# First loads of a fused transformer stack: three inputs as one array, and one whole weight quarter

## The edit

The conditioning (transposed, 64x8), the norm weight (64x256) and the transposed x of block 0 (128x512) are put into one array of 128 rows of 776 floats, with rows 64 to 127 of its first 264 columns zero. It is loaded by one transfer, first in SyncE's queue, into space that the value products of tiles 2 and 3 take later. The first up quarter is loaded by one transfer of 512 KB instead of two of 256 KB, still first in ScalarE's queue. The conditioning matmuls on TensorE and the scaling on VectorE now wait for the same transfer. The matmuls that make the other conditioning rows read the norm weight from the new place, which makes one of the four into two.

```diff
-                sp.dma_start(condw_in[:, 0:NB + D], cond_w[:, 0:NB + D]).then_inc(cond_in_ld, 16)
-                load_x_t(0)
+                sp.dma_start(first[:, :], first_in).then_inc(first_ld, 16)
                 load_x(0)
                 for q in range(1, QUARTERS):
                     load_up(q)
                 sp.dma_start(small[:, :], consts).then_inc(small_ld, 16)
-                load_x_t(1)
+                sp.dma_start(hb[1][:, :, :], x_turned).then_inc(xt_ld, 16)
                 load_x(1)
-                sp.dma_start(condw_in[:, NB + D:NB + 8 * D], cond_w[:, NB + D:NB + 8 * D]).then_inc(condw_ld, 16)
+                sp.dma_start(condw_in[:, :], cond_w).then_inc(condw_ld, 16)
...
-                act.dma_start(up_in(0, 0), w_up[0][:, 0:512]).then_inc(up_first_ld, 16)
-                act.dma_start(up_in(0, 1), w_up[0][:, 512:1024]).then_inc(up_ld[0], 16)
+                act.dma_start(slot_of(0)[:, 0:1024], w_up[0]).then_inc(up_ld[0], 16)
...
                 def up_high(q, c):
-                    if q == c == 0:
-                        act.wait_ge(up_first_ld, 16)
-                    else:
-                        act.wait_ge(up_ld[q], 16)
+                    act.wait_ge(up_ld[q], 16)
...
                 def a_scale(t):
-                    if t % 2 == 0:
-                        dve.wait_ge(xt_ld[t // 2], 16)
+                    if t == 0:
+                        dve.wait_ge(first_ld, 16)
+                    if t == 2:
+                        dve.wait_ge(xt_ld, 16)
...
-                    for j in range(4):
-                        ins = pe.matmul(bank_s[32 * j:32 * (j + 1), :], cond2[0:C, :], condw_in[:, NB + j * 512:NB + (j + 1) * 512],
+                    pe.matmul(bank_s[0:32, 0:D], cond2[0:C, :], norm_in, start=True, stop=True)
+                    pe.matmul(bank_s[0:32, D:2 * D], cond2[0:C, :], condw_in[:, 0:D], start=True, stop=True)
+                    for j in range(1, 4):
+                        ins = pe.matmul(bank_s[32 * j:32 * (j + 1), :], cond2[0:C, :], condw_in[:, j * 512 - D:(j + 1) * 512 - D],
                                         start=True, stop=True)
...
-                pe.wait_ge(cond_in_ld, 16)
+                pe.wait_ge(first_ld, 16)
                 for c in range(DC):
-                    ins = pe.matmul(ct0_ps[:, c], condw_in[:, NB + c * P:NB + (c + 1) * P], condw_in[:, 0:NB], start=True, stop=True)
+                    ins = pe.matmul(ct0_ps[:, c], norm_in[:, c * P:(c + 1) * P], cond_in, start=True, stop=True)
```

More of the change, by code:

```diff
@@ L82, with build @@
 QUERY, KEY, VALUE = range(3)
-def build(nc, x, x_turned, consts, cond_w, w_up, w_down, w_attn, w_ffn, w_hyper, w_base, out):
+def build(nc, x, x_turned, first_in, consts, cond_w, w_up, w_down, w_attn, w_ffn, w_hyper, w_base, out):
     adapter = nc.dram_tensor("adapter_weights", (2 * NB, HYPER), F32, kind="Internal").ap()
@@ L154, in build @@
              ("part_max", [P, TILES, QUARTERS], F32), ("abs_sum", [P, 2], F32),
-             *((n, [P, 1], F32) for n in ("w_scale", "w_rec")), ("condw_in", [C, NB + 8 * D], F32),
+             *((n, [P, 1], F32) for n in ("w_scale", "w_rec")), ("condw_in", [C, 7 * D], F32),
              ("gelu", [P, 3, QW], F32), ("prod_01", [P, 2, FF], F32),
@@ L159, in build @@
             [("wc_hi", [P, 3, PIECE], F32R), ("wc_lo", [P, 3, PIECE], F32R)])
-        (km0, prod_23), (act_hi, act_lo) = shared(
-            "km_pad", [("km0", [P, 4, DC * BS, L], F32), ("prod_23", [P, 2, FF], F32)],
+        (first,), (km0, prod_23), (act_hi, act_lo) = shared(
+            "km_pad", [("first", [P, NB + D + DC * BT], F32)],
+            [("km0", [P, 4, DC * BS, L], F32), ("prod_23", [P, 2, FF], F32)],
             [(n, [P, FC, BT], F32R) for n in ("act_hi", "act_lo")])
@@ L171, in build @@
         prod = [prod_01[:, 0], prod_01[:, 1], prod_23[:, 0], prod_23[:, 1]]
+        cond_in, norm_in = first[0:C, 0:NB], first[0:C, NB:NB + D]
+        x_t_in = [first[:, NB + D:].rearrange("p (c t) -> p c t", c=DC), hb[1][:, :, :]]
         a_h = [h[:, :, i * P:(i + 1) * P] for i in range(2)]
@@ L202, in build @@
         o_ps = [bank[:, :].rearrange("p (w c s l) -> p w c s l", w=2, c=DC, s=2) for bank in (bank_o, bank_u1)]
-        cond_in_ld, condw_ld, small_ld, base_ld, wb_ld = (
-            sem(n) for n in ("cond_in_ld", "condw_ld", "small_ld", "base_ld", "wb_ld"))
+        condw_ld, small_ld, base_ld, wb_ld = (
+            sem(n) for n in ("condw_ld", "small_ld", "base_ld", "wb_ld"))
         x_ld = [sem(f"x_ld{g}") for g in range(BLOCKS)]
-        xt_ld = [sem(f"xt_ld{g}") for g in range(BLOCKS)]
-        up_first_ld = sem("up_first_ld")
+        first_ld, xt_ld = sem("first_ld"), sem("xt_ld")
         up_ld = [sem(f"up_ld{q}") for q in range(QUARTERS)]
@@ L314, in load_x @@
                     sp.dma_start(X[:, 2 * g:2 * g + 2], x[g]).then_inc(x_ld[g], 16)
-                def load_x_t(g):
-                    sp.dma_start(hb[g][:, :, :], x_turned[g]).then_inc(xt_ld[g], 16)
                 def load_up(q):
                     sp.dma_start(slot_of(q // 2)[:, (q % 2) * 1024:(q % 2 + 1) * 1024], w_up[q]).then_inc(up_ld[q], 16)
-                sp.dma_start(condw_in[:, 0:NB + D], cond_w[:, 0:NB + D]).then_inc(cond_in_ld, 16)
-                load_x_t(0)
+                sp.dma_start(first[:, :], first_in).then_inc(first_ld, 16)
                 load_x(0)
@@ L735, in a_scale @@
                     dve.tensor_tensor(a_h[t % 2].rearrange("p c (b l) -> p c b l", l=L),
-                                      hb[t // 2][:, :, (t % 2) * P:(t % 2 + 1) * P].rearrange("p c (b l) -> p c b l", l=L),
+                                      x_t_in[t // 2][:, :, (t % 2) * P:(t % 2 + 1) * P].rearrange("p c (b l) -> p c b l", l=L),
                                       CT[:, C_NORM, :, 2 * t:2 * t + 2].unsqueeze(3).to_broadcast([P, DC, 2, L]),
@@ L1438 @@
     i = {k: np.asarray(v) for k, v in inputs.items()}
-    cond_w = np.concatenate([i["L0_cond_norm_w"], i["L1_cond_attn_gamma_w"], i["L1_cond_attn_beta_w"],
+    norm_w = i["L0_cond_norm_w"]
+    cond_w = np.concatenate([i["L1_cond_attn_gamma_w"], i["L1_cond_attn_beta_w"],
                              i["L1_cond_attn_alpha_w"], i["L1_cond_ffn_gamma_w"], i["L1_cond_ffn_beta_w"],
@@ L1460 @@
     shared = {
-        "w_up": w_up, "w_down": chunked(i["L0_cond_down_w"].T).reshape(P, -1),
+        "cond_w": cond_w, "w_up": w_up, "w_down": chunked(i["L0_cond_down_w"].T).reshape(P, -1),
         "w_attn": w_attn, "w_ffn": w_ffn, "w_hyper": w_hyper, "w_base": w_base,
@@ L1473 @@
         small[:, 32:43], small[:, 43:49] = vectors, masks
+        turned = tokens.reshape(BLOCKS, BT, DC, P).transpose(0, 3, 2, 1)
+        first = np.zeros((P, NB + D + DC * BT), np.float32)
+        first[0:C, 0:NB], first[0:C, NB:NB + D] = cond_t, norm_w.T
+        first[:, NB + D:] = turned[0].reshape(P, DC * BT)
         in_maps.append({"x": np.ascontiguousarray(tokens.transpose(0, 2, 1, 3)),
-                        "x_turned": np.ascontiguousarray(tokens.reshape(BLOCKS, BT, DC, P).transpose(0, 3, 2, 1)),
-                        "consts": small, "cond_w": np.ascontiguousarray(np.concatenate([cond_t, cond_w], 1)), **shared})
-    names = ["x", "x_turned", "consts", "cond_w", "w_up", "w_down", "w_attn", "w_ffn", "w_hyper", "w_base"]
+                        "x_turned": np.ascontiguousarray(turned[1]), "first_in": first, "consts": small, **shared})
+    names = ["x", "x_turned", "first_in", "consts", "cond_w", "w_up", "w_down", "w_attn", "w_ffn", "w_hyper", "w_base"]
     nc = bacc.Bacc("TRN2", target_bir_lowering=False, num_devices=1)
```

## The program it belongs to

```python
# x [64, 64, 256], cond [64, 64]; layer 0 of four (L1: attention + SwiGLU, L2: layer norm, L3: hyper-network adapter)
scale = cond @ norm_w.T + 1.0
ms = jnp.mean(x * x, axis=-1, keepdims=True)
h = x * (scale[:, None, :] * jax.lax.rsqrt(ms + EPS))
u = h @ up_w.T                                   # up_w [2048, 256]
val, gate = jnp.split(u, 2, axis=-1)
h = val * jax.nn.gelu(gate, approximate=False)
y = act_quant(h) @ weight_quant(down_w).T
return y + x
```

## Where the time went without the edit

| what | value |
|---|---|
| time, median of 3 runs | 158.5 us (158.4 to 159.56) |
| the profiled execution's own time | 158.99 us |
| its span, slowest core (5) | 157.1 us |
| spans of the other cores | 154.3 to 155.7 us |
| mean granted clock, core 5 / each other core | 0.946 / 0.978 |
| busy PE / DVE / ACT / POOL on core 5 | 86% / 58% / 51% / 34% |
| share of the chain that ended last: PE / DMA / DVE / ACT | 58% / 17% / 10% / 7% |
| of it, the DMA of the transposed x | 4% |

### Profiler output for the unedited kernel

The page is one execution under the profiler, slowest core; times in us unless marked ns, Lnnn a source line. Parts: engine busy times, 40 slices in busy tenths (PEclk is TensorE's granted clock), DMA queues, the critical chain, the costliest instruction groups (busy, mean ns, idle before and its releaser), DMA issues.

```text
span 157.1 us, 2945 instructions; the slowest of 8 cores (154.3 to 157.1 us)
## 1 busy us (share of the span) xinstructions
PE 135.0 (86%) x1128; PEld 99.5 (63%) x1128; DVE 91.6 (58%) x177; ACT 79.7 (51%) x162; POOL 53.8 (34%) x65
## 2 busy tenths in 40 slices
PE   7649997999979994926999999879999999997862
PEld 2237755757628742511885566557999898996651
DVE  0064687698695258760199567387367397733520
ACT  3174567674528799517337653565343424343341
POOL 3034658000200006936560000203325158998200
PEclk9955999999999999585799999999999999999999
DMA  5899999976878999978378999960379000000021
GB/s 118 199 315 260 184 419 340 298 269 225 267 152 242 282 348 305 234 260 309 73 263 234 307 399 300 349 223 8 63 173 360 9 0 2 4 0 0 0 71 67
DMA packets 9006, 31.15 MB, mean 198 GB/s; under 512 B 1312, under 2 KB 3936, under 8 KB 6304
## 3 DMA queue, kind: packets, MB, share of 16 engines
q1 hardware_dynamic: 8704, 30.44, 63.2%
q10 hardware_dynamic: 288, 0.52, 1.4%
HBM read 28.34 MB, written 2.62 MB: 197 GB/s over the span
## 4 chain that ended last, share of the span: by engine, by line
PE 58%; DMA 17%; DVE 10%; ACT 7%; issue 4%; POOL 1%; POOLq 0%; SPq 0%; DVEq 0%; ACTq 0%
DMA ring<-w_ffn 8%; PE bank_u L75 8%; PE bank_h L1094 8%; PE bank_u L76 7%; PE bank_u L77 7%; DMA ring<-w_hyper 5%; DMA hb<-x_turned 4%; PE bank_g L1208 2%; DVE km L874 2%; PE bank_p L75 2%; PE bank_p L77 2%; PE bank_p L76 2%; PE bank_u L1114 2%; PE bank_t L1101 2%; ACT wd_q L502 1%
## 5 line engine op out<-in xcount | busy, mean ns | idle before, releaser
L1094 PE MATMUL bank_h<-ring,small 128*32 128x512 f32 x128 | 18.4, 649 | 7.9 <-DMA ring<-w_hyper 4.8
L444 POOL TENSOR_TENSOR act_lo<-act_f,act_hi 128x256 fp32r<-128x256 f32 x16 | 11.8, 736 | 21.4 <-ACT act_hi L677 21.4
L391 POOL TENSOR_SCALAR mean_sq<-sumsq 128x2 f32<-128x2 f32 x6 | 1.1, 191 | 51.0 <-ACT xn L477 50.4
L437 POOL TENSOR_TENSOR wc_lo<-ring,wc_hi 128x1024 fp32r<-128x1024 f32 x6 | 14.2, 2394 | 6.2 <-ACT wc_hi L528 6.1
L75 PE MATMUL bank_u<-wa_hi,a_hi 128*128 128x512 f32 x22 | 10.4, 474 | 3.8 <-ACT a_hi L488 3.8
L520 ACT ACTIVATE hy_out<-bank_h 128x512 f32<-128x512 f32 x16 | 9.5, 595 | 4.9 <-PE bank_h L1094 4.8
L611 ACT ACTIVATE prob<-prob 128x512 f32<-128x512 f32 x8 | 5.0, 627 | 13.5 <-DVE prob L885 13.5
L677 ACT ACTIVATE act_hi<-act_f 128x256 fp32r<-128x256 f32 x16 | 6.7, 419 | 8.9 <-DVE act_f L953 8.9
L874 DVE TENSOR_SCALAR km<-k_raw,small 128x512 f32<-128x512 f32 x8 | 5.4, 744 | 9.8 <-ACT k_raw L599 9.8
L75 PE MATMUL bank_u<-h_hi,wc_hi 128*128 128x256 f32 x32 | 9.3, 292 | 1.1 <-ACT h_hi L532 0.9
L76 PE MATMUL bank_u<-wa_lo,a_hi 128*128 128x512 f32 x22 | 9.6, 438 | 0.0
(11 more groups left out here) (195 smaller groups left out, 386.2 us busy)
## 6 DMA issues: line engine op xcount, KB each, us to landing
ring<-w_hyper SPq DMA_DIRECT2D x16, 1024.0 KB, 9.1
ring<-w_ffn SPq DMA_DIRECT2D x3, 1024.0 KB, 7.8
adapter_weights<-hy_out SPq DMA_DIRECT2D x32, 64.0 KB, 5.8
ring<-w_up SPq DMA_DIRECT2D x3, 512.0 KB, 9.5
ring<-w_down SPq DMA_DIRECT2D x1, 1024.0 KB, 15.1
wb<-w_attn SPq DMA_DIRECT2D x1, 1024.0 KB, 18.4
wd<-adapter_weights SPq DMA_DIRECT2D x2, 512.0 KB, 6.6
wu<-adapter_weights SPq DMA_DIRECT2D x2, 512.0 KB, 7.7
```

The source lines that it names most:

```text
L437: pool.tensor_tensor(wc_lo[:, i, cols], slot_of(FFN_PIECE[i])[:, cols], wc_hi[:, i, cols].bitcast(F32), ALU.subtract).then_inc(ffn_lo_made, 1)
L444: pool.tensor_tensor(act_lo[:, m], act_f[:, m % 2], act_hi[:, m].bitcast(F32), ALU.subtract).then_inc(act_lo_made, 1)
L1094: ins = pe.matmul(bank_h[32 * j:32 * (j + 1), :], cond2[:, :], slot_of(HYPER_PIECE[k])[:, j * 512:(j + 1) * 512], start=True, stop=True)
```

## Timing with the edit

The edit saved 0.66% of the run time.

The changed kernel takes 158.32 us (median of 20 executions) beside 159.49 us for the kernel before (20 executions on the same chip); the ratio is 0.9934, with a 95% interval of 0.9905 to 0.9963. That is 0.7% faster: small, and outside the noise. In some executions of either kernel the cores of a die ran 10 us and more longer at a granted clock near 0.82; the ratios leave those executions out, mean spans leave those dies out, and means over the cores of a trace leave those cores out.

What follows compares the result with a forecast made beforehand. The first 10 us were taken as bound by loads. The slowest core gains 2.1 us at the front, some lost in later waits; the next slowest core then leaves about 1 us, giving 157.5 us, range 156.3 to 159.0.

Steps and rivals of the forecast that it cites:

- The joint array lands at 6.0 us on core 5, once 776 KB have moved in equal shares: First loads, core 5: the 388 KB transfer, sharing equally with the 512 KB one, lands at about 6.0 us.
- Conditioning and warm-up take 3.36 us behind the landing: TensorE's start: 3.36 us as on core 0, so core 5's first up matmul comes at 9.4 us, 0.7 us earlier.
- the forecast microsecond: Start of core 0, which gets its loads earlier: it was to start about a microsecond later with the change.
- The clock holds, which spares 1.4 us: First up matmuls: TensorE's long gap is split in two, sparing about seven matmuls of 0.20 us, 1.4 us.
- The slowest core gains and the next one then sets the end: Whole span: core 5 gains 2.1 us at the front, some lost later; the next slowest, 155.7 us, sets the end.
- about 1 us is left: Whole kernel: the gain expected to remain once the next slowest core sets the end, about 1 us.
- The strongest other side: First loads: landing at 7.5 us or later, TensorE idle over 3 us, low clock everywhere, about 160.3 us; slower 0.11.

## Looking back

### Why the prediction was right in its size and wrong in its way

**The outcome and its cause.** The change made the kernel 0.7% faster (ratio 0.9934), and the mean span of a core 0.7 to 0.85 us shorter. The cause, as far as the runs show it, is that the first loads go out as fewer and larger transfers. The joint array alone took 0.993 of the time before (mean span 0.64 us less), the whole quarter alone 0.994 (0.56 us less), and four more tiny transfers in the changed kernel took 0.52 ± 0.18 us of the gain away. At some 0.13 us each, the two that the change saves are an estimated 0.26 us of the 0.8. An earlier start of TensorE isn't seen: its first up matmul starts at a mean of 9.58 us before and 9.68 us after, the difference having an error of 0.28 us. With the transfers of before and only the conditioning matmuls held back until the transposed x had landed, the mean span rose by 0.64 us; with the transfers of before and the first two only exchanged it fell by no more than 0.16 ± 0.23 us. Fewer slow matmuls at the head may be another part: 6.8 instead of 8.4 up matmuls run at 0.43 instead of 0.23 us, an estimate of 0.3 us with an error of 0.24 us. A last 0.1 us is at the end of the span. What gives the rest, and by what way fewer transfers become time, stays open. In the traces most of the difference stands in the attention and hyper-network stage (60.58 to 60.09 us, two standard errors), but that stage is as short (60.0 to 60.1 us) with the conditioning held back, with the loads exchanged and with four more transfers, kernels that lack all or most of the gain.

**The time.** Forecast were 157.5 us, with 156.3 to 159.0 us, about 1 us of gain and most likely a change within 1%. Measured were 158.32 us; the kernel before, forecast from 158.5 us, came out at 159.49 us in the same measurement, so the gain is about 1.1 us. The sum came near by luck: most of its steps failed, and they cancel.

**The joint array lands at 6.0 us on core 5, once 776 KB have moved in equal shares.** It landed at 7.65 us on that core, and at a mean of 6.7 us over the cores. The bytes were as forecast (808 KB moved in 6 us there), and the shares nearly so: 0.38 MB in SyncE's queue and 0.43 MB in ScalarE's. What failed is the step from bytes moved to the landing. The array is spread over sixteen DMA engines, and on this core its sixteen parts were complete at times from 4.95 to 7.65 us, five of them by 6.0 us. When the last was, SyncE's queue had moved 0.74 MB, so the transfers behind the array were already under way while a part of it was still missing. The Trainium skill, in "DMA: Bandwidth & Descriptors", section "Queues, rings and completion order", says that a DMA engine takes turns between the queues packet by packet. The nearly equal bytes don't speak against that, and no run here varied the row length alone.

**Conditioning and warm-up take 3.36 us behind the landing.** From conditioning to the first up matmul it is 2.65 to 3.1 us in the changed kernel, on all but one of 22 cores. The 3.36 us of core 0 before held another wait: its transposed x landed at 6.32 us, and on that kernel the first up matmul follows that landing by 1.9 us wherever x is the last to come. Together with the landing at 6.7 us the 2.9 us in the mean give a first up matmul at 9.7 us, no earlier than before. The load gained a microsecond (7.7 to 6.7 us), and all of it went into the conditioning matmuls and the warm-up, which had been hidden behind the load. On core 5 the first up matmul came at 10.76 us and not at 9.4 us, on core 0 at 8.95 us and so 0.7 us later than before, near the forecast microsecond.

**The clock holds, which spares 1.4 us.** It failed. In the profile of the changed kernel four of eight cores have a granted clock of 0.50 (1.2 GHz) from 10 to 14 us, against one before; over all traces it is six of 22 cores against two of 16. Most other cores show 1.00 there, but they had not reached full pace at all by then or only late: core 5 of the changed kernel ran its conditioning matmuls in 1.02 us and its warm-up in 2.32 us, and its first up matmuls at the slow pace until 12.6 us. It had four slow up matmuls against eleven before, just the seven that were forecast, but not because a clock held. Splitting the idle time of TensorE into up to 3.7 us before the conditioning matmuls and up to 0.9 us behind the warm-up did not keep the clock up. In the mean over the cores the slow up matmuls fell from 8.4 to 6.8, an estimate of 0.3 us at 0.20 us each, where 1.4 us stood in the sum. Warming up for longer brought them to 3.5 without a gain in the span that can be told from noise. The Trainium skill, in "TensorE: Matmul & The Clock Gate", section "What's actually happening", says that the number of matmuls at the low rate differs between executions of one kernel. The traces agree: a mean of 6.4 in one trace of the kernel before and of 10.4 in the other, with 1 to 13 on single cores.

**The slowest core gains and the next one then sets the end.** This came from one trace in which core 5 was late. In a second trace of the kernel before it is core 7 that is late, and the mean over all cores fell by 0.7 to 0.85 us, nearly as much as the time of the slowest. So "about 1 us is left" was near the measured size for a wrong reason.

**The strongest other side,** the array landing at 7.5 us or later with the low clock on all cores, happened in part on single cores. In the first trace the array landed at 7.84 and 7.65 us on two of eight cores and at 7.36 us on a third, and TensorE idled 3.1 to 3.5 us there. These three had 4 to 7 slow up matmuls, fewer than the 12 or 13 of the four cores with the clock at 0.50, which had idled only 1.4 to 2.6 us. So in this trace the longer idle time did not go with the lower clock.

### What to carry to other kernels

When a load is made to land earlier, look at what was hidden behind it: here a microsecond of landing was paid straight back by a 1 us matmul group and a warm-up that had been free. Join small transfers at the head of a saturated load stream, since each one also delays the issue of all behind it. And when the time is the slowest of eight cores that start by luck, judge a change of half a percent by the mean span of many executions, not by one pair of traces.

### What the runs showed of the hardware

- **A queue's share changed with the form of its transfers.** In ScalarE's queue the first up quarter as two transfers (rows of 2 KB) was complete at a mean of 6.5 to 6.7 us; as one transfer (rows of 4 KB), with SyncE's queue as before, at 5.3 us, while the conditioning input (rows of 1 KB) in SyncE's queue slipped from 5.0 to 6.5 us. Beside the joint array (rows of 3.1 KB) the two halves were complete at 8.9 us and the whole quarter at 7.1 to 7.3 us, with the array at 6.7 us both times. The number of transfers and the row length changed together, so it isn't shown which of the two does it.
- **The parts of one transfer land far apart.** On core 5 of the changed kernel the sixteen parts of a 388 KB transfer were complete from 4.95 to 7.65 us, while its queue had moved 0.74 MB.
- **A granted clock of 1.00 in the first windows can be a stretch without a grant.** On 14 of 16 cores of the kernel before the first grant is at 9.2 to 16.6 us, and up matmuls ahead of it follow each other at 0.43 us, not at the 0.23 us of full pace.
- **A transfer of 4 KB costs its queue 0.45 us of issue** (0.89 us for two on SyncE), and with a backlog behind it about 0.13 us of the whole span (0.52 ± 0.18 us for four, two in each queue).
- **Most stages repeat to within 0.2 us from core to core** while two do not: the first 21 us (standard deviation 0.8 to 1.0 us) and the stage fed by w_hyper (0.6 to 0.9 us). Nearly all the spread of the spans comes from them.
